# A graph-attention kernel: the residual rows take the final shift in the first k projection, and the last stage is reordered

**Trace summary.** How to read it: one execution, slowest core, us unless ns; L and a number is a source line. 1 busy time by engine, 2 the same in 40 slices (tenths; PEclk the granted TensorE clock), 3 DMA queues, 4 the chain that set the end, 5 groups by cost and what they waited for, 6 DMA issues and landing times. The chain is left out here.

```text
span 4622.0 us, 62768 instructions
## 1 busy us (share of the span) xinstructions
PE 3140.1 (68%) x13154; PEld 2422.4 (52%) x13154; DVE 2159.0 (47%) x3664; ACT 1555.2 (34%) x2323; POOL 2060.0 (45%) x1921
## 2 busy tenths in 40 slices
PE   4963323647679896774896387989777659756633
PEld 4941212535557675553685355767655448643322
DVE  2532214545522122445565775422244456486766
ACT  2542310037733332221331143333322223204476
POOL 1336644621100245674683061014477648504598
PEclk9985555667889998998897598999899979867755
DMA  5744431047622224663444401222366534450155
GB/s 175 219 135 93 87 89 17 1 127 212 195 69 93 87 91 123 174 171 110 118 131 126 111 0 43 93 87 91 103 172 170 161 83 130 113 156 5 36 164 160
DMA packets 318001, 522.23 MB, mean 113 GB/s; under 512 B 164436, under 2 KB 176089, under 8 KB 300186
## 3 DMA queue, kind: packets, MB, share of 16 engines
q1 hardware_dynamic: 131888, 355.87, 25.4%
q0 software_dynamic: 186048, 165.69, 15.2%
HBM read 273.35 MB, written 262.22 MB: 116 GB/s over the span
## 5 line engine op out<-in xcount | busy, mean ns | idle before, releaser
L1624 PE MATMUL psP<-w_high,x_high 128*125 128x512 f32 x1920 | 790.3, 412 | 310.0 <-PEq L1620 309.9
L1624 PE MATMUL psP<-w_high,x_low 128*125 128x512 f32 x1920 | 777.4, 405 | 0.0
L1624 PE MATMUL psP<-w_low,x_high 128*125 128x512 f32 x1920 | 776.6, 404 | 0.0
L1576 DVE TENSOR_TENSOR x_low<-xT,x_high 128x1000 fp32r<-128x1000 f32 (+1 forms) x320 | 300.8, 941 | 728.5 <-DVEq L1574 728.1
L1624 PEld LDWEIGHTS psP<-w_high,x_high 128*125 128x125 f32 x1920 | 367.8, 192 | 458.3 <-issue 370.9
L1534 ACT ACTIVATE row<-psP 125x512 f32<-125x512 f32 x480 | 287.5, 599 | 952.0 <-ACTq L1533 952.0
L1568 POOL TENSOR_TENSOR row<-row,bias_row 125x512 f32<-125x512 f32 x160 | 206.6, 1291 | 782.5 <-POOLq L1567 782.5
L1624 PEld LDWEIGHTS psP<-w_high,x_low 128*125 128x125 f32 x1920 | 368.0, 192 | 96.0
L1624 PEld LDWEIGHTS psP<-w_low,x_high 128*125 128x125 f32 x1920 | 368.6, 192 | 87.9
L1524 ACT ACTIVATE x_high<-xT 128x1000 fp32r (+3 forms) x320 | 265.9, 832 | 161.7 <-ACTq L1519 136.4
L1827 POOL DMA_INDIRECT v_rows<-v,src_i x160 | 211.0, 1319 | 173.0 <-issue 158.3
(11 more groups left out here) (285 smaller groups left out, 6113.1 us busy)
## 6 DMA issues: line engine op xcount, KB each, us to landing
k<-row SPq DMA_DIRECT2D x160, 224.0 KB
q<-row SPq DMA_DIRECT2D x160, 224.0 KB
v<-row SPq DMA_DIRECT2D x160, 224.0 KB
attn_rows<-agg SPq DMA_DIRECT2D x40, 896.0 KB
agg_l<-xT SPq DMA_DIRECT2D x40, 448.0 KB
agg<-xT SPq DMA_DIRECT2D x20, 896.0 KB
xin_d<-in_x SPq DMA_DIRECT2D x40, 448.0 KB
x_rows<-xin_d SPq DMA_DIRECT2D x20, 896.0 KB
```

The source lines that it names most:

```text
L1576: nc.vector.tensor_tensor(x_low[:, b], xs, x_high[:, b], ALU.subtract).then_inc(s["split_ready"], 1)
L1624: last = nc.tensor.matmul(psP[k % 4][0:PARTS], x[:, b, c, j * PARTS:(j + 1) * PARTS], w[:, c], start=n == 0, stop=n == len(parts) - 1)
```

**Old kernel.**

- time, median of 3 runs: 4629.47 us
- lowest and highest: 4615.35, 4635.1 us
- the profiled execution's own time: 4623.71 us
- its span in the profile: 4622.0 us
- TensorE busy: 3140.1 us (68%)
- VectorE busy: 2159.0 us (47%)
- GpSimd busy: 2060.0 us (45%)
- ScalarE busy: 1555.2 us (34%)
- the last stage's first transfer, issued at: 4357.14 us
- the last stage's first column operation on ScalarE, begun at: 4363.47 us
- first and last store of k of layer 0, issued at: 1310.5 and 1531.3 us

**Computes.**

```python
x1 = x + message_passing(x, ...)
h = relu(layernorm(x1))
for l in range(2):
    q, k, v = (h @ Wq[l].T + bq[l]) * scaling, h @ Wk[l].T, h @ Wv[l].T
    attn = segment_softmax_sum(q[dst], k[src], v[src]) @ Wo[l].T + bo[l]
    h = batchnorm(h + attn)
    h = batchnorm(h + relu(h @ W1[l].T + b1[l]) @ W2[l].T + b2[l])
out = x1 + (layernorm(h) * ln_g + ln_b)
```

**Patch.** Two functions change. `project` gets an argument that is given for the k projection of layer 0 alone: there, beside its own store, SyncE loads each tile of x1 into one of three new buffers, GpSimd adds ln_b, and SyncE stores the tile back to where it came from. The other projections keep their stores as they were. In `finish` the addition of ln_b is gone. ScalarE writes the columns of four tiles in four instructions of 500 elements instead of sixteen of 125, PSUM holds eight banks (four pairs) instead of four, VectorE takes over two small operations of GpSimd (variance plus epsilon, minus the mean), and its order is such that the statistics of the next group are taken ahead of the multiplication and the addition of this one. The loads of x1 no longer wait for ln_g.

```diff
-def project(chip, sb, ps, T, xT, weight, bias, table, scores, normalise):
+def project(chip, sb, ps, T, xT, weight, bias, table, scores, normalise, final_shift=None):
...
+    if final_shift is not None:
+        x1, shift_row = sb("x1_rows", [PARTS, 3, D]), sb("shift_row", [PARTS, D])
+        x1_in, x1_shifted, x1_out = ([chip.sem(f"{name}_{n}") for n in range(3)] for name in ("x1_in", "x1_shifted", "x1_out"))
+        x1_t = tiles_of(T.x1)
+        TURN = 6
     if scores is not None:
         on_pool, on_vector_tile, on_vector_end, on_tensor_end, on_scalar_end = scores(chip, sb, ps, T)
 
...
         @block.sync
         def _(sp):
+            def tile(rows, t):
+                return rows[:, ds(t, 1)].rearrange("p a d -> p (a d)")
+
+            def store(t, b):
+                sp.wait_ge(row_ready[b], 1)
+                sp.sem_inc(row_ready[b], -1)
+                rows_dma(sp, tile(table_t, t), row[:, b], row_out[b])
+
+            def load_x1(t, n):
+                sp.wait_ge(x1_out[n], ROWS_DMA)
+                sp.sem_inc(x1_out[n], -ROWS_DMA)
+                rows_dma(sp, x1[:, n], tile(x1_t, t), x1_in[n])
+
+            def store_x1(t, n):
+                sp.wait_ge(x1_shifted[n], 1)
+                sp.sem_inc(x1_shifted[n], -1)
+                rows_dma(sp, tile(x1_t, t), x1[:, n], x1_out[n])
+
             for b in range(2):
                 sp.sem_inc(row_out[b], ROWS_DMA)
-            with sp.Fori(0, TILES // 2) as i:
-                for b in range(2):
-                    sp.wait_ge(row_ready[b], 1)
-                    sp.sem_inc(row_ready[b], -1)
-                    rows_dma(sp, table_t[:, ds(i * 2 + b, 1)].rearrange("p a d -> p (a d)"), row[:, b], row_out[b])
+            if final_shift is None:
+                with sp.Fori(0, TILES // 2) as i:
+                    for b in range(2):
+                        store(i * 2 + b, b)
+            else:
+                sp.dma_start(shift_row[:], final_shift.unsqueeze(0).to_broadcast([PARTS, D])).then_inc(chip.sem("shift_in"), 16)
+                for n in range(3):
+                    sp.sem_inc(x1_out[n], ROWS_DMA)
+                load_x1(0, 0)
+                load_x1(1, 1)
+                with sp.Fori(0, TILES // TURN) as i:
+                    for n in range(TURN):
+                        store(i * TURN + n, n % 2)
+                        load_x1(i * TURN + n + 2, (n + 2) % 3)
+                        store_x1(i * TURN + n, n % 3)
+                for n in range(TILES % TURN):
+                    store(TILES // TURN * TURN + n, n % 2)
+                    store_x1(TILES // TURN * TURN + n, n % 3)
+                for n in range(3):
+                    sp.wait_ge(x1_out[n], ROWS_DMA)
+                    sp.sem_inc(x1_out[n], -ROWS_DMA)
...
         def _(pool):
             if scores is not None:
                 on_pool(pool)
+            if final_shift is not None:
+                def shifted(n):
+                    pool.wait_ge(x1_in[n], ROWS_DMA)
+                    pool.sem_inc(x1_in[n], -ROWS_DMA)
+                    nc.gpsimd.tensor_tensor(x1[:, n], x1[:, n], shift_row[:], ALU.add).then_inc(x1_shifted[n], 1)
+
+                pool.wait_ge(chip.sem("shift_in"), 16)
+                pool.sem_inc(chip.sem("shift_in"), -16)
+                with pool.Fori(0, TILES // TURN):
+                    for n in range(TURN):
+                        shifted(n % 3)
+                for n in range(TILES % TURN):
...
-def finish(chip, sb, ps, T, xT, gain, shift, out):
+def finish(chip, sb, ps, T, xT, gain, out):
 
     nc = chip.nc
     x1 = sb("x1", [PARTS, 2, GROUP, D])
-    column = sb("column", [128, 2, 2, KC, PARTS])
-    gain_row, shift_row = sb("gain_row", [PARTS, D]), sb("shift_row", [PARTS, D])
+    column = sb("column", [128, 2, KC, GROUP * PARTS])
...
-    psZ = ps("psZ", 4, [128, D])
+    psZ = ps("psZ", 8, [128, D])
...
         @block.sync
         def _(sp):
-            for o, i_ in ((gain_row, gain), (shift_row, shift)):
-                sp.dma_start(o[:], i_.unsqueeze(0).to_broadcast([PARTS, D])).then_inc(chip.sem("bias_in"), 16)
-            sp.wait_ge(chip.sem("bias_in"), 32)
-            sp.sem_inc(chip.sem("bias_in"), -32)
-            sp.sem_inc(chip.sem("gains_here"), 1)
-            sp.sem_inc(chip.sem("shifts_here"), 1)
-
...
+            sp.dma_start(gain_row[:], gain.unsqueeze(0).to_broadcast([PARTS, D])).then_inc(chip.sem("bias_in"), 16)
             for b in range(2):
                 sp.sem_inc(stored[b], ROWS_DMA)
                 load(b, b)
+            sp.wait_ge(chip.sem("bias_in"), 16)
+            sp.sem_inc(chip.sem("bias_in"), -16)
+            sp.sem_inc(chip.sem("gains_here"), 1)
...
             def scales(u):
                 pool.wait_ge(s["var_ready"], 1)
                 pool.sem_inc(s["var_ready"], -1)
-                nc.gpsimd.tensor_scalar(rstd[:, u], mv[:, u, :, 1], LN_EPS, None, ALU.add).then_inc(pooled, 1)
-                nc.gpsimd.tensor_scalar(off[:, u], mv[:, u, :, 0], -1.0, None, ALU.mult).then_inc(pooled, 1)
-                pool.wait_ge(pooled, 2)
-                pool.sem_inc(pooled, -2)
                 nc.gpsimd.tensor_tensor(rstd[:, u], rstd[:, u], T.minus_half[0:PARTS].to_broadcast([PARTS, 2]), ALU.pow)\
                     .then_inc(pooled, 1)
                 pool.wait_ge(pooled, 1)
                 pool.sem_inc(pooled, -1)
                 nc.gpsimd.tensor_tensor(off[:, u], off[:, u], rstd[:, u], ALU.mult).then_inc(s["normed"], 1)
 
...
-            pool.wait_ge(chip.sem("shifts_here"), 1)
-            pool.sem_inc(chip.sem("shifts_here"), -1)
-            scales(0)
-
-            def shifted(b, u):
-                rows = x1[:, b, 2 * u:2 * u + 2]
-                nc.gpsimd.tensor_tensor(rows, rows, shift_row[:].unsqueeze(1).to_broadcast([PARTS, 2, D]), ALU.add)\
-                    .then_inc(s["sum_ready"], 1)
-
-            with pool.Fori(0, GROUPS // 2 - 1):
-                for b in range(2):
-                    pool.wait_ge(x_in[b], ROWS_DMA)
-                    pool.sem_inc(x_in[b], -ROWS_DMA)
-                    for u in range(2):
-                        shifted(b, u)
-                        scales(1 - u)
-            for b in range(2):
-                pool.wait_ge(x_in[b], ROWS_DMA)
-                pool.sem_inc(x_in[b], -ROWS_DMA)
+            with pool.Fori(0, GROUPS):
                 for u in range(2):
-                    shifted(b, u)
-                    if (b, u) != (1, 1):
-                        scales(1 - u)
+                    scales(u)
 
...
+            def columns(g, b, chunks):
+                for c in chunks:
+                    nc.scalar.activation(column[:, b, c], xT[:, c, ds(g * (GROUP * PARTS), GROUP * PARTS)], ACT.Identity,
+                                         bias=T.bn_off[:, c:c + 1], scale=T.bn_scale[:, c:c + 1]).then_inc(s["column_ready"], 1)
+
+            def norm(b, u):
                 act.wait_ge(s["normed"], 1)
                 act.sem_inc(s["normed"], -1)
                 act.wait_ge(s["z_free"], 1)
                 act.sem_inc(s["z_free"], -1)
                 for k in range(2):
-                    nc.scalar.activation(z[:, u, k], psZ[2 * u + k][0:PARTS], ACT.Identity, bias=off[:, u, k:k + 1],
+                    nc.scalar.activation(z[:, u, k], psZ[4 * b + 2 * u + k][0:PARTS], ACT.Identity, bias=off[:, u, k:k + 1],
                                          scale=rstd[:, u, k:k + 1]).then_inc(adone, 1)
                 act.wait_ge(adone, 2)
                 act.sem_inc(adone, -2)
                 act.sem_inc(s["psZ_free"], 1)
                 act.sem_inc(s["z_ready"], 1)
...
+            act.sem_inc(s["psZ_free"], 4)
+            columns(0, 0, range(KC))
+            columns(1, 1, range(KC))
+            with act.Fori(0, GROUPS // 2 - 1) as i:
+                for b in range(2):
+                    norm(b, 0)
+                    act.wait_ge(s["column_free"], 1)
+                    act.sem_inc(s["column_free"], -1)
+                    columns(i * 2 + b + 2, b, (0, 1))
+                    norm(b, 1)
+                    columns(i * 2 + b + 2, b, (2, 3))
+            for b in range(2):
+                norm(b, 0)
+                norm(b, 1)
...
         def _(pe):
-            with pe.Fori(0, PAIRS // 2):
-                for u in range(2):
-                    pe.wait_ge(s["psZ_free"], 1)
-                    pe.sem_inc(s["psZ_free"], -1)
-                    for k in range(2):
-                        pe.wait_ge(s["column_ready"], KC)
-                        pe.sem_inc(s["column_ready"], -KC)
-                        for c in range(KC):
-                            last = nc.tensor.transpose(psZ[2 * u + k][0:PARTS, c * 128:(c + 1) * 128], column[:, u, k, c],
-                                                       T.ident[:])
-                        last.then_inc(s["psZ_ready"], 1)
+            with pe.Fori(0, GROUPS // 2):
+                for b in range(2):
+                    pe.wait_ge(s["column_ready"], KC)
```

(139 more changed lines are left out.)

**Predicted.** The prediction took GpSimd to bound the last stage and TensorE the first k projection. It summed -64 us in the last stage and +48 us in the projection to about -16 us: 4613 us, range 4570 to 4672.

**After the run.** Slower: a run takes 0.95% more time than it did.

| | before | after |
|---|---|---|
| median | 4616.6 us (7 runs, 4613.92 to 4635.1) | 4660.54 us (7 runs, 4657.13 to 4678.66) |
| ratio | | 1.0095, 95% interval 1.0076 to 1.0115 |
| the profiled execution | 4623.71 us, span 4622.0 | 4673.43 us, span 4671.7 |

A forecast was written before the change was run, and what follows sets the result against it.

The forecast's parts named there:

- The last stage: Last stage: GpSimd bounds it; relieved, VectorE becomes the limit at 4.6 us a pair, saving about 64 us with the start.
- a start that is 6 us earlier: Start of the last stage: columns no longer wait for the two rows asked for, an estimated 6 us saved.
- its 1.45 us saved a pair: Last stage: 1.45 us saved in each of 40 pairs, about 58 us.
- The mechanism of the loss in the k projection: First k projection: three SyncE transfers a tile take 2.9 us, already over TensorE's 2.78 us.
- The 0.97 us: First k projection: one store costs SyncE about 0.97 us, given its waits of 1.8 us a tile.
- the size of the wait for the x1 store: First k projection: load waits for a store issued one transfer earlier; 3.4 us a tile expected, about 48 us lost.
- The strongest way to end slower: First k projection: stores land in 3 us, a tile takes 4.2, 115 us lost, time 4680; slower overall had chance 0.27.
- Its 250 GB/s for the three streams: First k projection: 92 GB/s at a DMA share of 0.29 become some 250 GB/s, so a store lands later.

**Why the prediction was wrong.**

**The last stage was forecast well.** The step was: GpSimd bounds it, VectorE takes over at an estimated 4.6 us a pair, and about 64 us are saved. Measured: 4.61 us a pair instead of 6.15, so 62 us over 40 pairs, and a start that is 6 us earlier, as forecast; the stage took 196.7 us instead of 264.9 in the traces, and 57 us less in the medians when the new last stage was run without the shift in the projection (4559.1 us against 4616.5). The forecast's own working was a little off: 50 us for 8.5 pairs are 5.9 us a pair, from which its 1.45 us saved a pair doesn't follow.

**The mechanism of the loss in the k projection was forecast too: SyncE becomes the limit.** The prediction took some 0.97 us for the issue of one transfer and 2.9 us for three, which is over TensorE's 2.78 us a tile. Measured: 3.05 us. Of the loss this part is (3.05 - 2.79) x 79, about 20 us. The 0.97 us came from a mean wait of 1.8 us with two long waits in it; in the steady part the wait was 1.63 us, which leaves 1.16 us for a store. The measured three lie between, at 1.02 us each.

**What failed is the size of the wait for the x1 store.** In each tile's turn SyncE issues a k store, a load of x1 and a store of x1, and before the load it waits until the x1 store that last used the buffer, issued one transfer earlier, has landed. The prediction gave a tile 3.4 us, about 0.5 us of it for that wait, from the 1.3 us that a lone store takes to land once its issue is over. Measured: 1.10 us of wait in each tile, and 4.15 us a tile. A lone store lands 2.3 us after its issue began; in the changed kernel, between a load and a k store, an x1 store landed after 2.9 us and the next load went out after 3.26. SyncE comes to the wait some 1.7 us after the x1 store's issue began, when one k store is issued, so a store that lands like a lone one would have left about 0.6 us of wait: the prediction said that the store would land later, but its 0.5 us holds nothing for that. As only one k store is issued between the two, the difference falls straight on SyncE's turn. So the projection lost 107 us instead of 48. That is the mis-sized term; the saving at the end was nearly right, and the sum turned from -16 to +44 us. The strongest way to end slower, which the prediction named with a 3 us landing, 4.2 us a tile and a loss of 115 us, is what happened. (Its 250 GB/s for the three streams don't go with its 3.4 us either: 768,000 bytes a tile would make 226 GB/s. Measured were 182.)

**The main cause of the measured outcome is SyncE's turn in the first k projection, and above all the wait inside it.** With x1 loaded one tile ahead instead of two, so that three transfers lie between a store and the load that needs its buffer, the same kernel took 4588.5 us instead of 4660.5. That is 0.69% under the kernel before, with three buffers and all the bytes as they were. Of the 101 us that the x1 traffic costs (without it the kernel took 4559.1 us), the new order gave back 72: the wait fell from 1.10 to 0.13 us a tile.

**It wasn't the bandwidth.** In the changed kernel the projection moved 182 GB/s at a DMA share of 0.59; loaded one tile ahead it moved 234 at 0.75. With half of the x1 columns it moved only 157 GB/s at 0.51, and a tile still took 3.25 us.

**But the bytes of the other streams stretched a store's landing.** With half of the x1 columns the wait fell from 1.10 to 0.13 us a tile. The x1 stores, half as large, landed in 1.9 us instead of 2.9; the k stores, as large as before, landed in 2.3 us, as they do alone, instead of 2.8. The Trainium skill ("DMA: Bandwidth & Descriptors", section "Latency and other measured facts") says that the receipt round trip to the target memory is the dominant part of a transfer's fixed cost, and that the fixed cost is smaller when HBM is lightly loaded. The traces agree with it in direction, 2.3 us alone and 2.8 us beside two other streams, but no run here can tell memory latency from queueing behind other packets.

**Nor was it TensorE's clock.** The granted clock was 0.90 in the stretch from 1350 to 1550 us, a mean over stretches at both of its levels (1.2 and 2.4 GHz), against 1.00, the upper level, in the projection before. But SyncE's waits hold no line for a finished row there: TensorE's rows were ready before SyncE came to store them, and TensorE itself stood waiting for 44.8 of these 200 us. The clock was 0.99 again when x1 was loaded one tile ahead, with the wait gone and the kernel otherwise the same, so the lower clock came with the waits and wasn't their cause.

**What stays open** is the last 29 us (4588.5 - 4559.1). SyncE waited 0.13 us a tile in that run and spent the other 3.1 us on issuing, against TensorE's 2.79, which accounts for them; but the run that cut the number of transfers, two tiles of x1 at a time, didn't get under 3.31 us a tile. There a store of two tiles took 4.73 us to let the next load go, and the wait was back. No run took the issuing away with the wait staying away, and none gave the x1 transfers to another engine to issue. Nor is it settled whether the x1 traffic slows a later stage: the feed-forward of layer 0 took 199 to 202 us in the four traced kernels with that traffic and 190 to 193 us in the two without, and the one of layer 1 took 3 to 4 us less with it.

**What to carry to other kernels.**

A queue that issues in order and also waits is a stage of the pipeline like any engine: add up its issues and its waits for each tile, and compare them with the tile time of the engine that it serves, before traffic is moved into a stage that looks idle. For each wait, count what is issued between the transfer waited for and the wait itself; that many issues have to cover the landing time, and the landing time has to be taken under the load that the change brings, not from a lone transfer. Which tile a buffer is loaded for, and when in the turn, can be worth more than the buffer: here the order alone was worth 72 us.

**What the runs showed that I had not expected.**

- A 250 KB store landed 2.3 us after its issue began when it was alone, and after 2.8 to 2.9 us between two other transfers of its size (182 GB/s); with x1 loaded one tile ahead (234 GB/s) it took 3.0 to 3.1 us. A store of half that size landed in 1.9 us, and one of 500 KB in 3.9 to 4.4 us.
- Two operations on 125x2 elements cost 1.26 and 1.06 us each on GpSimd in the last stage, and 0.16 us each on VectorE. In the first pair, beside statistics that VectorE read from PSUM, GpSimd did them in 0.23 us; later they fell beside VectorE's multiplication and addition, and the one that began at 4503.01 us ended at 4504.09, just after the multiplication that ran from 4502.62 to 4504.01. The Trainium skill ("SBUF — State Buffer", section "Who interferes with whom") says that a VectorE instruction with two SBUF inputs and a GpSimd instruction that reads SBUF exclude each other; this trace agrees.
- Four column operations of 500 elements on ScalarE took 795 ns each where sixteen of 125 took 479 each, 59.6 us for the stage instead of 126.6.
- In the run with two tiles of x1 at a time, the k store issued right behind the x1 store had one issue of 0.66 to 1.30 us instead of 0.33 in each of 36 turns.
